# Six small embedding fields looked up on TensorE instead of gathered, in a three-layer field-interaction kernel

## The chip, the core and the metric

The kernel runs on one core of a Trainium2 chip. The metric is the device time of one execution in microseconds. A profiled execution has its own time, and the trace of it a span, which is a little shorter; both are told below.

## What is computed

512 samples have 32 fields each. For every sample, one row of 16 numbers is taken from the table of each field (tables of 1000 to 125000 rows), which gives e (512 x 32 x 16). Three layers follow, and a small MLP:

```python
x0 = e; xk = x0
for W in (W0, W1, W2):                 # W: (32, hk, 64); hk = 32, 64, 64
    xk = relu(einsum('bmd,bhd,mhk->bkd', x0, xk, W))
    outs.append(sum(xk, axis=2))       # (512, 64)
h = concatenate([outs..., dense_ctx], axis=1)      # 208 wide
y = relu(relu(h @ W_top1 + b1) @ W_top2 + b2) @ W_top3
```

All in float32. Six of the tables, those of fields 8, 9, 10, 19, 20 and 23, have 1000 rows.

## The kernel before, in words

**Units.** The 512 samples are cut into nine units (line 18): two small ones of 32 samples, then seven full ones of 64. A unit's x0 has 32 fields and, as columns, its samples times 16 (512 columns in a small unit, 1024 in a full one).

**From ids to x0.** DVE adds the ids to the first row of each table (lines 655 to 658). GpSimd gathers: one indirect DMA fetches one row per partition, so a small unit takes 8 and a full unit 16 (`gather`, line 355). The gathers of a unit go into `gath[p % 2]`. PE transposes them (`transpose_x0`, line 702), ACT copies the result out of PSUM and stores it to a scratch tensor in DRAM with two DMAs (`copy_x0`, line 478). SP's queue then loads x0 several times over, shifted by fields, with every row repeated for four partitions (`load_shifts`, line 290): 16 chunks of 128 partitions, twelve in a buffer of the unit's parity (`x0sh_own`) and four in a shared one, besides `x0rep` and `x0far` for layer 0. A load into a buffer waits until layer 2 of the unit that had it is through on PE (`p2_used`).

**The layers.** Layer 0: DVE multiplies four chunks by `x0rep` (line 605), PE multiplies them by the weights. Layer 1: DVE multiplies 16 chunks, two to an instruction, by the spread result of layer 0 into a ring of five slots (line 618), and PE accumulates over them. Layer 2: the same 16 chunks times the result of layer 1, in place; DVE does most of them (`dve_chunks`, lines 214 and 634, the first ones by halves at 629), GpSimd some (`pool_chunks`, lines 208 and 392): chunks 8 and 9 of a small unit, 2, 3, 8 and 9 of a full one. ACT takes the results out of PSUM (lines 431 and 442), and GpSimd adds up over the 16 columns of a sample (`sum_z`, line 370).

**The order.** Every engine's order is written out by hand. On DVE and PE: layer 1 of unit p, layer 0 of unit p + 1, layer 2 of unit p. The transposes of a later unit stand inside PE's layer 2: unit 2's before the sixth group of unit 0, unit 3's inside layer 1 of unit 2, all others before the second group of the unit two before. GpSimd's loop (line 399) spreads the gathers over four places in a unit's layer 1 and one after its layer 2; `before, after` in line 400 has their numbers, and 8 gathers of unit 2 are issued ahead of the loop. Behind the gathers of layer 1 comes GpSimd's own layer 2.

**The beginning.** SP queues ids, row bases, the identity, w0 in two parts, w1, w2 and the MLP's weights (lines 309 to 324), and then waits for the store of unit 0's x0. PE transposes unit 0 as soon as its gathers have landed, and issues 32 matmuls of the identity until DVE has the first products (`keep_busy(32, ...)`, line 828; they are instructions of line 700).

## Time and profile before

| what | value |
|---|---|
| device time, median of 3 runs | 343.04 us (342.26 to 343.22) |
| time of the profiled execution | 345.76 us |
| its span in the trace | 344.0 us |

Engines in the rows: PE is TensorE (PEld its weight loads), DVE VectorE, ACT ScalarE, POOL GpSimd, SP the sync engine with its DMA queue; a q behind the name is the engine's queue, which issues DMAs. `L693` is line 693 of the kernel. In a timeline, a row has the start, the duration, engine, line and operation, what it writes from what, how many were merged, and in brackets the idle time before it with what ended it. Names of tiles stand without their numbers (`acc`, `x_ps`). "issue" is time in which the engine waited for nothing that the profile shows. PEclk is the granted clock as a share of 2.4 GHz.

### The profile page before, as it was taken

To read this page: it belongs to the slowest core of one execution; us is meant where nothing else is said; L and a number is where in the kernel's file an instruction comes from. 1 tells how busy PE (TensorE), PEld (TensorE's weight loads), DVE (VectorE), ACT (ScalarE), POOL (GpSimd) and SP (SyncE) were. 2 spreads that over 40 slices of the span, in tenths; PEclk is the share of its full clock that TensorE was granted. 3 is DMA by queue.
4 is the path that set the end of the run, shared out by engine and by line. 5 is a ranking of instruction groups with operands and counts; after the bars stand their busy time and mean duration, and the time that the engine had idled before them with its cause. 6 is when DMAs were issued, how large, how long until landed. Compare 5 with 4: busy or idle time off the path is not lost.

```text
span 344.0 us, 4493 instructions
## 1 busy us (share of the span) xinstructions
PE 306.9 (89%) x1766; PEld 147.6 (43%) x1766; DVE 291.4 (85%) x169; ACT 93.8 (27%) x183; POOL 234.2 (68%) x246
## 2 busy tenths in 40 slices
PE   0197689697967999999999999999999999999997
PEld 0194456263323335643334346533343364443246
DVE  2008699899959999799999999999999989996960
ACT  1001330530163011821082115510541137005112
POOL 4777775787749977498789876887795105910940
PEclk9998989898988899999999999999999999999999
DMA  6569667995695699177937991479649931400000
GB/s 209 148 196 366 178 249 234 409 394 183 195 401 239 236 403 406 49 263 277 412 140 236 410 410 37 183 258 391 263 109 416 422 131 63 183 0 2 0 0 2
DMA packets 23791, 78.27 MB, mean 228 GB/s; under 512 B 11509, under 2 KB 16121, under 8 KB 18522
## 3 DMA queue, kind: packets, MB, share of 16 engines
q1 hardware_dynamic: 12466, 75.35, 56.7%
q10 hardware_dynamic: 7208, 1.58, 2.3%
q0 software_dynamic: 4096, 1.06, 2.3%
q8 instruction: 14, 0.23, 0.3%
q14 instruction: 7, 0.06, 0.0%
HBM read 76.40 MB, written 1.57 MB: 227 GB/s over the span
## 4 chain that ended last, share of the span: by engine, by line
PE 41%; DMA 18%; POOL 14%; DVE 12%; issue 10%; ACT 2%; SPq 2%; ACTq 0%; DVEq 0%; POOLq 0%
PE acc L693 30%; POOL gath L359 12%; DMA x0far<-x_scratch 6%; DMA gath<-table,rows_sb 5%; DVE x0sh_own L634 5%; DMA x0sh_own<-x_scratch 4%; PE x_ps L693 3%; DVE x0sh_shared L634 3%; DMA x_scratch<-x_t 3%; DVE ring L618 3%; PE aux L815 2%; ACT x_ps L431 2%; PE aux L714 1%; POOL relu_z L368 1%; DVE x0sh_shared L629 1%
## 5 line engine op out<-in xcount | busy, mean ns | idle before, releaser
L693 PE MATMUL acc<-ring,w_sb 128*64 128x512 f32 (+1 forms) x720 | 150.2, 568 | 11.6 <-DVE ring L605 9.7
L359 POOL DMA_INDIRECT gath<-table,rows_sb x128 | 122.2, 954 | 42.8 <-issue 32.5
L618 DVE TENSOR_TENSOR ring<-x0sh_own,x_ps 128x2048 f32<-128x2048 f32 (+1 forms) x54 | 106.6, 2040 | 0.0
L693 PEld LDWEIGHTS acc<-ring,w_sb 128*64 128x64 f32 x720 | 62.6, 143 | 90.3 <-issue 64.0
L392 POOL TENSOR_TENSOR x0sh_own<-x0sh_own,x_sb 128x1024 f32<-128x1024 f32 (+1 forms) x34 | 75.4, 2253 | 35.2 <-ACT x_sb L431 35.1
L693 PE MATMUL acc<-x0sh_own,w_sb 128*64 128x512 f32 (+1 forms) x384 | 75.6, 541 | 0.3 <-DVE x0sh_own L634 0.3
L634 DVE TENSOR_TENSOR x0sh_own<-x0sh_own,x_ps 128x2048 f32<-128x2048 f32 (+1 forms) x36 | 68.1, 1952 | 0.0
L605 DVE TENSOR_TENSOR ring<-x0sh_own,aux 128x2048 f32<-128x2048 f32 (+1 forms) x18 | 36.4, 2044 | 27.3 <-DMA x0sh_own<-x_scratch 19.1
L431 ACT ACTIVATE x_ps<-acc 64x512 f32<-64x512 f32 (+1 forms) x70 | 36.9, 527 | 76.2 <-PE acc L693 58.7
L693 PEld LDWEIGHTS acc<-x0sh_own,w_sb 128*64 128x64 f32 x384 | 26.8, 137 | 42.5 <-issue 35.2
L618 DVE TENSOR_TENSOR ring<-x0sh_shared,x_ps 128x2048 f32<-128x2048 f32 (+1 forms) x18 | 36.0, 2040 | 0.0
L368 POOL TENSOR_TENSOR relu_z<-relu_z 128x128 f32<-128x128 f32 (+2 forms) x48 | 26.2, 545 | 7.7 <-ACT relu_z L442 5.7
L693 PE MATMUL acc<-x0sh_shared,w_sb 128*64 128x512 f32 (+1 forms) x128 | 28.8, 568 | 0.0
L714 PE MATMUL aux<-ident,gath 128*64 128x128 f32 x64 | 6.8, 328 | 22.2 <-DMA gath<-table,rows_sb 22.2
L442 ACT ACTIVATE relu_z<-acc 128x512 f32<-128x512 f32 (+1 forms) x26 | 14.3, 548 | 42.3 <-PE acc L693 41.7
L634 DVE TENSOR_TENSOR x0sh_shared<-x0sh_shared,x_ps 128x2048 f32<-128x2048 f32 (+1 forms) x11 | 20.6, 1892 | 2.8 <-ACT x_ps L431 2.8
L431 ACT ACTIVATE x_sb<-relu_z 64x512 f32<-64x512 f32 (+1 forms) x36 | 20.9, 582 | 1.3
L629 DVE TENSOR_TENSOR x0sh_shared<-x0sh_shared,x_ps 128x1024 f32<-128x1024 f32 (+1 forms) x16 | 16.8, 1082 | 3.6 <-ACT x_ps L431 3.6
L714 PEld LDWEIGHTS aux<-ident,gath 128*64 128x64 f32 x64 | 4.8, 160 | 26.6 <-issue 15.8
L495 ACT ACTIVATE aux<-x0rep 128x512 f32<-128x512 f32 x16 | 9.0, 592 | 26.1 <-DMA x0rep<-x_scratch 26.0
L693 PEld LDWEIGHTS acc<-x0sh_shared,w_sb 128*64 128x64 f32 x128 | 11.2, 148 | 8.0 <-issue 4.4
L700 PE MATMUL acc<-ident 128*128 128x128 f32 x78 | 11.8, 321 | 0.0
(53 smaller groups left out, 127.3 us busy)
## 6 DMA issues: line engine op xcount, KB each, us to landing
x0sh_own<-x_scratch SPq DMA_DIRECT2D x14, 2048.0 KB, 14.5
x0sh_own<-x_scratch SPq DMA_DIRECT2D x18, 1024.0 KB, 8.3
x0sh_shared<-x_scratch SPq DMA_DIRECT2D x7, 2048.0 KB, 7.8
x0rep<-x_scratch SPq DMA_DIRECT2D x7, 512.0 KB
gath<-table,rows_sb POOLq DMA_INDIRECT x128
x0sh_own<-x_scratch SPq DMA_DIRECT2D x4, 512.0 KB, 5.3
x0sh_shared<-x_scratch SPq DMA_DIRECT2D x2, 1024.0 KB, 9.0
w_sb<-w SPq DMA_DIRECT2D x2, 512.0 KB, 6.4
```

The source lines that it names most:

```text
L359: pool.indirect_dma_start(out=gath[p % 2][:, D * jj:D * jj + D], out_offset=None, in_=table, in_offset=bass.IndirectOffsetOnAxis(ap=rows_s ...
L368: nc.gpsimd.tensor_tensor(out, a, b, ALU.add).then_inc(then, 1)
L392: nc.gpsimd.tensor_tensor(chunk, chunk, x2_sb[:, 0:width(p)], ALU.mult).then_inc(p2_pool, 1)
L431: last = nc.scalar.activation(x[64 * half:64 * half + 64, step * t:step * t + n], src[64 * t:64 * t + 64, 0:n], ACT.Relu)
L442: nc.scalar.activation(relu_z[l][:, 0:n], src[:, 0:n], ACT.Relu).then_inc(acc_read, 1)
L605: nc.vector.tensor_tensor(ring_slot(p, turn), x0_chunks(p, GC * n, GC), over(aux, p, GC), ALU.mult).then_inc(ring_ready, 1)
L618: nc.vector.tensor_tensor(by_tile(ring_slot(p, turn), p), by_tile(x0_chunks(p, GC * g, GC), p), over_tiles(x1_ps, p, GC), ALU.mult).then_i ...
L629: nc.vector.tensor_tensor(half, half, x2_half, ALU.mult).then_inc(p2_dve, 1)
L634: nc.vector.tensor_tensor(chunk, chunk, over_tiles(x2_ps, p, n), ALU.mult).then_inc(p2_dve, 1)
L693: last = nc.tensor.matmul(to[64 * t:64 * t + 64, 0:n], w, prod[:, n * t:n * t + n], start=start, stop=stop)
L700: nc.tensor.matmul(to[:, 0:P], ident[:], ident[:], start=True, stop=True)
L714: last = nc.tensor.matmul(x0_ps(p)[64 * t:64 * t + 64, P * jh:P * jh + P], gath[p % 2][:, P * jh + 64 * t:P * jh + 64 * t + 64], ident[:], ...
```

## The change

The fields are reordered on the host so that the six 1000-row fields come last (the weights of the layers are permuted to match). For the seven full units, these six fields are no longer gathered:

- SP loads, ahead of ident and w0, three replicated pieces of their ids (448 samples times two fields, the same row to all 128 partitions), a constant tile `look`, and the six tables as 125 partitions of six 512-byte runs (a run is eight rows).
- DVE takes the lower three bits of the ids (`take_lo`), makes for each field a 0/1 matrix of 125 runs x 448 samples (`take_run`); PE multiplies the table by it (`find_run`), which picks each sample's run; DVE blanks all but the sample's row of the run (`take_row`); PE folds the 128 partitions to 16 and gathers the six fields in one PSUM tile (`find_row`). ACT copies this tile out and stores it into the scratch rows of all seven full units (`store_looked`).
- A full unit then takes 13 gathers, not 16 (`FJ_MAX = M // 4 + UPPER`, with `UPPER` 5), stored in three DMAs. The unused columns of `gath` are cleared once.
- The numbers of gathers in GpSimd's loop change: 5 of unit 2 ahead of the loop, `(3, 2, 2, 1)` and then 3 for unit 0, `(3, 3, 2, 2)` and 3 for all others. Unit 3's transposes move into layer 2 of unit 1, unit 2's from the sixth to the fourth group of unit 0.
- GpSimd takes chunks 2, 3, 8 and 9 of layer 2 in the small units too, and DVE one instruction less there.
- w2 and the MLP's weights are queued behind unit 0's x0; ACT and PE wait for the MLP's at unit 1, PE for w2 before layer 2 of unit 0.
- 6 warming matmuls instead of 32. The sum of w0 on DVE comes behind the lookup.

Scratch space of the lookup lies in the halves of `x0sh_own` that small units don't use; SP waits for the store of the looked-up fields before it loads unit 2.

```diff
+LOOKED = (8, 9, 10, 19, 20, 23)
+UPPER = (M // 2 - LOOK) // 2
+FJ_MAX = M // 4 + UPPER
+FJS = tuple(M * n // P if n < 64 else FJ_MAX for n in UNITS)
...
         def pool_chunks(p):
 
-            if p < SMALL:
-                return 8, 9
             return (2, 3, 8, 9, 11) if p >= NU - 2 else (2, 3, 8, 9)
...
+            sp.dma_start(look_sb, look).then_inc(look_in, 16)
+            for j in range(0, LOOK, 2):
+                src = bass.AP(ids_late.tensor, LATE * j, [[0, P], [1, 2 * LATE]])
+                sp.dma_start(late_sb[:, LATE * j:LATE * j + 2 * LATE], src).then_inc(late_in[j // 2], 16)
+            src = bass.AP(table.tensor, (table.shape[0] - LOOK * LOOK_ROWS) * D, [[P, LOOK_P], [LOOK_ROWS * D, LOOK], [1, P]])
+            sp.dma_start(tab_sb.rearrange("p (f r) -> p f r", r=P), src).then_inc(tab_in, 16)
...
-            gather(8)
+            gather(5)
             for p in range(NU):
-                before, after = {0: ((2, 2, 2, 2), 0), 1: ((4, 4, 3, 3), 6)}.get(p, ((3, 3, 3, 3), 4))
+                before, after = ((3, 2, 2, 1) if p == 0 else (3, 3, 2, 2)), 3
...
+            for j in range(LOOK):
+                take_lo(j)
+            dve.wait_ge(look_in, 16)
+            take_run(0)
+            take_row(0)
+            dve.wait_ge(gathered[0], gathered_until(0))
+            take_run(1)
+            for j in range(2, LOOK):
+                take_run(j)
+                take_row(j - 1)
+            take_row(LOOK - 1)
             dve.wait_ge(w0_in, 16)
             dve.wait_ge(w0b_in, 16)
             nc.vector.tensor_tensor(w0_sb[:], w0_sb[:], w0_bwd_sb, ALU.add).then_inc(w0_sym, 1)
...
+            def find_run(j):
+                pe.wait_ge(hot_ready, j + 1)
+                if j >= 3:
+                    pe.wait_ge(picked_ready, j - 2)
+                nc.tensor.matmul(run_ps[j % 3], tab_sb[:, P * j:P * j + P], hot[j % 3], start=True, stop=True).then_inc(run_ready, 1)
+            def find_row(j):
+                pe.wait_ge(picked_ready, j + 1)
+                at = D * (LOOK - 1 - j)
+                nc.tensor.matmul(looked_ps, look_sb[:, at:at + LOOK * D], picked_sb[j % 2], start=(j == 0),
+                                 stop=(j == LOOK - 1)).then_inc(field_done, 1)
+            pe.wait_ge(look_in, 16)
+            pe.wait_ge(tab_in, 16)
             pe.wait_ge(ident_in, 16)
+            pe.wait_ge(gath_cleared, 1)
+            find_run(0)
+            find_row(0)
             transpose_x0(0)
-            keep_busy(32, acc[1])
+            find_run(1)
+            for j in range(2, LOOK):
+                find_run(j)
+                find_row(j - 1)
+            find_row(LOOK - 1)
+            keep_busy(6, acc[1])
             pe.wait_ge(w0_sym, 1)
             layer0(0)
...
-                    if p == 2 and g == 1:
-                        transpose_x0(3)
...
-                    if p + 2 < NU and p != 1 and n == (1 if p else 5):
+                    if p + 2 < NU and n == (1 if p else 3):
                         transpose_x0(p + 2)
```

## Rows read from the trace of the kernel before

**Rows 1.** The page's head and its engine totals: busy us, share, instructions.

```profile
span 344.0 us, 4493 instructions
PE 306.9 (89%) x1766; PEld 147.6 (43%) x1766; DVE 291.4 (85%) x169; ACT 93.8 (27%) x183; POOL 234.2 (68%) x246
```

**Rows 2.** Waits of DVE and PE: for whom, us in total, times, longest.

```profile
DVE ring L605 <- DMA x0sh_own<-x_scratch: 19.1, 4, 17.8
DVE ring L605 <- issue: 8.1, 3, 3.9
DVE x0sh_shared L629 <- ACT x_ps L431: 3.6, 3, 2.0
...
PE aux L714 <- DMA gath<-table,rows_sb: 22.2, 6, 15.8
```

**Rows 3.** Timeline of DVE alone, layer 0, 1 and 2 products.

```profile
25.04 2.52 DVE L605 TENSOR_TENSOR ring<-x0sh_own,aux 128x1024 f32<-128x1024 f32 x2 [17.81 <-DMA x0sh_own<-x_scratch]
...
30.14 6.87 DVE L618 TENSOR_TENSOR ring<-x0sh_own,x_ps 128x1024 f32<-128x1024 f32 x6
...
42.16 1.22 DVE L605 TENSOR_TENSOR ring<-x0sh_own,aux 128x1024 f32<-128x1024 f32 x1 [2.88 <-issue]
...
47.37 5.74 DVE L634 TENSOR_TENSOR x0sh_own<-x0sh_own,x_ps 128x1024 f32<-128x1024 f32 x5
...
63.45 2.29 DVE L605 TENSOR_TENSOR ring<-x0sh_own,aux 128x2048 f32<-128x2048 f32 x1 [1.29 <-issue]
...
76.19 13.27 DVE L618 TENSOR_TENSOR ring<-x0sh_own,x_ps 128x2048 f32<-128x2048 f32 x6
...
97.77 2.29 DVE L605 TENSOR_TENSOR ring<-x0sh_own,aux 128x2048 f32<-128x2048 f32 x1 [3.92 <-issue]
...
153.41 13.27 DVE L618 TENSOR_TENSOR ring<-x0sh_own,x_ps 128x2048 f32<-128x2048 f32 x6
...
188.65 13.27 DVE L618 TENSOR_TENSOR ring<-x0sh_own,x_ps 128x2048 f32<-128x2048 f32 x6
```

**Rows 4.** Timeline of PE alone: transposes, warming matmuls, layer 2.

```profile
15.82 0.70 PE L714 MATMUL aux<-ident,gath 128*64 128x128 f32 x4 [15.82 <-DMA gath<-table,rows_sb]
16.45 9.79 PE L700 MATMUL acc<-ident 128*128 128x128 f32 x64
...
83.05 1.12 PE L714 MATMUL aux<-ident,gath 128*64 128x128 f32 x8 [2.37 <-DMA gath<-table,rows_sb]
...
110.52 1.12 PE L714 MATMUL aux<-ident,gath 128*64 128x128 f32 x8 [2.52 <-DMA gath<-table,rows_sb]
...
114.24 10.47 PE L693 MATMUL acc<-x0sh_own,w_sb 128*64 128x512 f32 x48
```

**Rows 5.** Busy times in four stretches; last three: PEclk, DMA share, GB/s.

```profile
3.00:13.00 10.00, 0.00 (x0) 0.00 (x0) 1.39 (x4) 0.00 (x0) 7.12 (x7) 1.00 0.94 290
13.00:16.00 3.00, 0.18 (x2) 0.21 (x4) 0.00 (x0) 0.00 (x0) 2.08 (x4) 1.00 0.10 15
34.00:37.00 3.00, 3.00 (x26) 2.32 (x24) 3.00 (x4) 0.00 (x0) 2.33 (x5) 0.81 0.10 20
83.00:86.50 3.50, 3.45 (x16) 1.70 (x18) 3.50 (x2) 0.38 (x1) 2.59 (x4) 0.53 0.34 62
```

**Rows 6.** Groups of POOL by shape: busy us, mean ns, idle before and releasers.

```profile
L359 POOL DMA_INDIRECT gath<-table,rows_sb x128 | 122.2, 954 | 42.8 <-issue 32.5 <-DVE ring L618 4.3 <-DVE rows_sb L658 3.6
...
L392 POOL TENSOR_TENSOR x0sh_own<-x0sh_own,x_sb 128x512 f32<-128x512 f32 x4 | 5.0, 1286 | 0.0
```

**Rows 7.** Timeline of the beginning: the sum of w0 and the gather beside it.

```profile
6.28 0.96 DVE L664 TENSOR_TENSOR w_sb<-w_sb,x_sb 128x768 f32<-128x768 f32 x1 [2.25 <-DMA x_sb<-w_bwd]
...
6.72 1.33 POOL L359 DMA_INDIRECT gath<-table,rows_sb  x1 [0.30 <-issue]
```

**Rows 8.** The chain that ended last: start, us, what; a store and a gather.

```profile
31.11 5.30 DMA x_scratch<-x_t
...
104.56 5.92 DMA gath<-table,rows_sb
```

More of the change, by code:

```diff
@@ L34 @@
 SLOT = ROWS * PAIR
-FJ_MAX = M // 2
-FJS = tuple(M * n // P for n in UNITS)
+LOOKED = (8, 9, 10, 19, 20, 23)
+FIELDS = tuple(f for f in range(M) if f not in LOOKED) + LOOKED
+LOOK = len(LOOKED)
+LOOK_ROWS = 1000
+RUN = P // D
+LOOK_P = LOOK_ROWS // RUN
+UPPER = (M // 2 - LOOK) // 2
+FJ_MAX = M // 4 + UPPER
+FJS = tuple(M * n // P if n < 64 else FJ_MAX for n in UNITS)
+LATE = sum(UNITS[SMALL:])
 H1 = 512
@@ L314, in _ @@
             sp.dma_start(w1_sb[:], w1).then_inc(w1_in, 16)
+            wait_stored(0)
+            load_rep(0)
+            load_own(0, 0)
+            load_far(0)
+            for g in range(1, NL - 1):
+                load_own(0, g)
+            load_shared(0)
             sp.dma_start(w2_sb[:], w2).then_inc(w2_in, 16)
@@ L901, in gather_places, with look_arrays @@
     sample = P * i + at + part % n
-    field = (P // n) * 8 * (jj // 8) + 8 * (part // n) + jj % 8
-    return sample, field
+    lower = 8 * (part // n) + jj
+    if u < SMALL:
+        return sample, lower
+    return sample, np.where(jj < 8, lower, M // 2 + UPPER * (part // n) + jj - 8)
+def look_arrays():
+    part = np.arange(P)
+    fold = np.zeros((P, (2 * LOOK - 1) * D + 2), np.float32)
+    fold[part, (LOOK - 1) * D + part % D] = 1.0
+    fold[:, -2] = RUN * part
+    fold[:, -1] = part // D
+    return fold
 def kernel(**inputs):
@@ L910 @@
     fwd, bwd, used_fwd, used_bwd = layer0_rows()
-    w0 = np.asarray(inputs["L0_rec_W0"]).reshape(M * M, K)
-    ids = np.asarray(inputs["ids"])
-    tables = [np.asarray(inputs[f"tbl_{f}"]) for f in range(M)]
+    order = np.array(FIELDS)
+    w0 = np.asarray(inputs["L0_rec_W0"])[order][:, order].reshape(M * M, K)
+    ids = np.asarray(inputs["ids"])[:, order]
+    tables = [np.asarray(inputs[f"tbl_{f}"]) for f in FIELDS]
     first_row = np.cumsum([0] + [t.shape[0] for t in tables])[:M].astype(np.int32)
```

119 lines of the change are left out of this document (90 added, 29 removed).

## The prediction

> **What bounds the kernel now.** I read the engine totals of the page first [rows 1]: VectorE (DVE) is busy 291.4 of 344.0 us, TensorE (PE) 306.9, GpSimd (POOL) 234.2. No engine is full, so the question is when each of them stands still. The waits view answers for DVE and PE [rows 2], the timeline of DVE says where [rows 3], that of PE who was late [rows 4].
>
> From 153.41 to 188.65 DVE goes from the first layer-1 product of unit 4 to that of unit 5 without a gap: 35.2 us a full unit is DVE's own work. From there on the kernel is bound by DVE, and a change that leaves DVE's 16 + 4 + 12 chunks of a full unit alone gains nothing there but gaps. The gaps of DVE lie earlier: it starts at 25.04, waits 2.88 at 42.16, 1.29 at 63.45 and 3.92 at 97.77 for x0 (8.1 in three waits "issue"; the three short DMA waits behind them are 19.1 - 17.8 = 1.3 together), and three times for ACT, 3.6 in all, 2.0 the longest [rows 2, 3]. The last kind is PE being late. PE waits for gathers six times, 22.2 us; without the first, 15.8, that leaves 6.4, of which 2.37 at 83.05 and 2.52 at 110.52 [rows 2, 4]. After the first of these the granted clock is 0.53 over 83 to 86.5 [rows 5], mostly the 1.2 GHz level, after PE had idled.
>
> So the middle of the kernel hangs on POOL's gathers. One gather takes 0.954 us [rows 6], with 0.30 of "issue" before the next [rows 7]: 1.25 each, 20.0 us for the 16 of a full unit.
>
> **The change, part by part.**
>
> *Gathers.* 13 instead of 16 per full unit is 3 x 1.25 = 3.75 us less of POOL in each, and it lets the order be moved: unit 3 is now gathered within unit 1's layer 1 and unit 4 within unit 2's, and the transposes of unit 3 go from layer 1 of unit 2 (83.05) to layer 2 of unit 1 (some 73). This is what closes the gap at 97.77: unit 3's x0 gets stored some 7 us earlier.
>
> *Layer 2 of units 0 and 1.* POOL takes chunks 2 and 3 too, 1.286 us each [rows 6]; DVE loses one pair instruction a unit, 5.74 / 5 = 1.15 us [rows 3]. DVE is in line there, so twice -1.15. POOL pays 2.6 us a unit; it lies behind the next unit's first products.
>
> *Lookup on PE.* 12 matmuls over 448 columns, two before unit 0's transposes, ten after. Nearest row: the warming matmuls that they replace, 64 instructions of 128 columns in 9.79 us [rows 4], 0.153 each; times 448/128 and two instructions a matmul, 1.07. Ten are 10.7 us, from 16.5 to 27.2, then six warming ones (1.8): PE is free at 29.0 instead of 26.2. Bounds: 3.8 us for the ten by the 512-column row (48 in 10.47, half of the array's columns each), 12.3 by the first transposes (four of 128 columns in 0.70).
>
> *Lookup on DVE.* 18 instructions of 448 columns. From the one of 768 columns at 0.96 us [rows 7], 0.56 each; 0.96 is the upper end. The six masks run while loads come in; the other twelve alternate with PE, which is slower. The sum of w0, which ran at 6.28, now follows them: layer 0 of unit 0 starts near 27.5, not 25.04, and layer 1 of unit 0 near 32.9, not 30.14: +2.8 by PE. This is hidden by what comes next: layer 1, 9.1 us long (30.14 to the wait before 42.16), takes to 42.0, and unit 1's data is not there before 45.2 (below), a cover of 3.2.
>
> *POOL beside it.* The gather beside the w0 sum took 1.33 instead of 0.954 [rows 6, 7]. Five instructions with both inputs in SBUF run while unit 1 is gathered: 5 x 0.38 = 1.9 us later (0 to 2.8). Covered by the same wait.
>
> *Loads ahead of unit 0.* SP now queues 0.09 MB of constants, 1.38 MB of replicated ids and 0.38 MB of table ahead of ident, w0 and w1; w2 and the MLP weights (1.55 MB) go behind unit 0's x0. Before, 3 to 13 us moved 290 GB/s and 13 to 16 was nearly empty (share 0.10) [rows 5]. Through the table there are 1.93 MB, 0.12 of it moved by 3 us: 1.81 / 0.29 = 6.2, so it lands at 9.2. Then a matmul, a DVE step, a matmul (1.07 + 0.56 + 1.07, with handovers 3.0 to 3.9) end by 13.1; the transposes wait for their gathers until 15.82 [rows 4] anyway. Cost nothing, hidden by 2.7 us; if that cover is gone, all of it goes one for one into the start.
>
> The row has only loads over 16, 80 or 128 partitions, at 290 GB/s together. The table goes to 125. The Trainium skill (DMA: Bandwidth & Descriptors, section "Why a DMA increments its semaphore by 16 and not by 1") says that such a copy uses the largest number of engines up to 16 that divides the slowest dimension, which is 5 here; no row here shows it. By it the table would take 16/5 as long, an estimate of 4.2 us for 1.3, land near 12.1, and the sum would be up to 0.5 us worse.
>
> *w2 and MLP weights behind unit 0's x0.* Before, DMA fell idle at 34 (share 0.10 from 34 to 37 [rows 5]), and only then did the store of unit 1's x0, 5.30 us under way [rows 8], end; its loads started at 36.4, and DVE's product came at 42.16. Now 1.55 MB / 0.29 = 5.3 us more stand in the same queue, to 39.3. Unit 1's loads start 2.9 later, **+3.0** on layer 0 of unit 1. Bounds 0 (they slip into gaps) and 5.3.
>
> *ACT and SP.* ACT has one copy and one store more near 35, where it waits. Full units store in three DMAs for two, 0.4 us more to issue, before loads that wait for buffers. SP's wait for the looked-up rows comes at unit 2's loads, some 20 us after their store. Nothing each, bounds 0 to 0.4.
>
> *New wait on PE.* The transposes of unit 3 stand in front of PE's layer 2 of unit 1. POOL is through with unit 0 near 52 (unit 1's layer 0 ends on DVE near 48, and its z sum follows); 13 gathers are 16.3 us, the sums between them some 3, so the last is issued near 70.4, an estimate. There DMA is full with unit 2's loads, and a gather issued like that (104.56) took 5.92 to land [rows 8]: 76.3. PE gets there some 4 us after unit 2's last layer-0 product (69.2), near 73.3, and stands 3.0 us, with layer 2 of unit 1 queued behind it, then runs at half clock as after 83.05. DVE still has ring slots, but the end of PE's layer 1 of unit 2 is late. A 2.52 stall at 110.52 cost DVE 2.0 later; here PE has a small unit's slack, so I take **+1.5**, bounds 0 and 3.0.
>
> *Sum, along DVE*, against the profiled execution (span 344.0 of 345.76 us; the median of the runs, 343.04, is 2.7 lower, and I take the differences off the median):
>
> - layer 0 of unit 1: +3.0; layer 2 of unit 0: -1.15, so +1.85.
> - layer 0 of unit 2 (63.45): the store of unit 2 follows PE's layer 2 of unit 0 and its transposes moved two groups ahead; the 1.29 gap takes most of the delay up, leaving +1.0.
> - layer 2 of unit 1: -1.15, so -0.15 at 76.19.
> - gap at 97.77: -3.92 and some 0.5 of the 1.3 of DMA waits, so -4.6.
> - new wait on PE: +1.5, so -3.1.
> - the 2.0 us wait (PE late after 110.52): gone, so -5.1; unit 4 is gathered by 98, well before PE asks at some 104.
> - the two other waits for ACT, 3.6 - 2.0 = 1.6 together, come later; the three smaller gather waits of PE, 1.5 together, go: -1.0, so -6.1.
>
> 343.04 - 6.1 = **336.9 us**.
>
> **Rivals.**
>
> 1. *Everything is covered.* The weights slip into gaps and the last gather of unit 3 lands in time: without the +3.0 and the +1.5, less 1.9 that unit 2's own chain keeps, -8.7 and 334.3. With unit 2 stored 1.5 us earlier too, 332.8. For it: DMA share 0.10 in 13 to 16 and 34 to 37. Against it: the store of unit 1, which needed 5.30 us in a full queue [rows 8], and the gather that needed 5.92.
> 2. *The lookup is the bound of the start*: the ten matmuls and their steps run one after another, 1.07 + 0.56 + 1.07 and three handovers of 0.2 = 3.3 us a field, or 16.5 for five, ending at 33 and not 27.2. That is 5.8 more; 3.2 of it is covered by the wait for unit 1: -6.1 + 2.6 = -3.5, 339.5, and 341 with the matmuls at the first transposes' pace (1.6 more). The order written (field j+1's first matmul ahead of field j's second) speaks against it.
> 3. *No gain: POOL is not what was short.* If x0 of unit 3 is late for another reason (its loads wait for buffers of unit 1), the 4.4 at 97.77 stays, and with it most of the 2.0: 343.04 - 6.1 + 4.4 + 1.6 = 342.9. Against it: PE waited for the gather itself at 83.05.
> 4. *Slower: the replicated ids come in slowly.* One row goes to 128 partitions. At a quarter of 290 GB/s the 1.38 MB take 19.0 us for 4.7, 14.3 more; ident is in the same queue behind them, so unit 0's transposes come 14.3 - 2.7 = 11.6 later and the whole start with them: -6.1 + 11.6 = +5.5, 348.5. It decides from a landing of the table later than 9.2 + 2.7 + 6.1 = 18.0. Against it: unit 0's x0 is read four times over by its loads, too, and they are served.
>
> **How the numbers follow.** My sum 0.50, rival 1 0.21, rival 2 0.11, rival 3 0.06, rival 4 0.12. The time is that of the sum, 336.9. Its bounds: weights 0 to 5.3 for 3.0, PE wait 0 to 3.0 for 1.5, with some of each taken up: 334 to 340. The range of 8 in 10 takes in rival 1 to 332 and rival 2 to 341.5: 332 to 341.5. About 0.3%, 1 us, is what a measurement of this kernel tells from none. Faster by more: the sum and rivals 1 and 2, 0.82; the same: 0.06; slower: rival 4, 0.12.
>
> **What the profile would show.** Right: DVE's product at 97.77 follows its forerunner with no gap, and PE has no gather wait after the one of unit 3; DVE's busy time falls by 2.3 and rises by some 10 in the lookup; layer 0 of unit 1 begins near 45, after a longer DMA-bound stretch; the 35.2 us period stays. The step on PE's new wait is right if the transposes of unit 3, near 73, show some 3 us for gathers; wrong if none. The forecast is wrong if the first product of DVE comes after 31 (rivals 2 and 4; in 4 the masks are late, in 2 they are early and PE is busy), or if a new wait turns up in the steady period.

## The result, and the profile after

The changed kernel takes 346.12 us (median of 6 runs, 345.25 to 347.99) against 343.04: ratio 1.0102, 95% interval 1.0075 to 1.0130. It is slower by about 3 us, where 336.9 was forecast. Beside the experiments, on a second chip, it came out at 1.0101 (1.0060 to 1.0141). There the single runs of the kernel before spread from 339.5 to 346.9, and its profiled execution, 345.76, is one of the slower ones. So what follows goes by ratios over 6 to 12 runs each. Single profiles are used for the order of events; profiles of kernels that are alike up to a place can still differ by 1 us there.

Head and engine totals after [rows 1]; then the waits of DVE and of PE [rows 2]:

```profile
span 345.5 us, 4465 instructions
PE 309.3 (90%) x1738; PEld 144.2 (42%) x1738; DVE 300.3 (87%) x188; ACT 94.2 (27%) x184; POOL 219.8 (64%) x229
```

```profile
DVE ring L664 <- issue: 10.0, 2, 5.9
...
DVE x0sh_shared L688 <- ACT x_ps L473: 1.9, 3, 1.5
...
PE x_ps L933 <- DMA ident<-eye: 14.4, 1, 14.4
...
PE aux L816 <- DMA gath<-table,rows_sb: 3.8, 2, 2.4
```

POOL's work fell by 14, as intended. PE's waits for gathers fell too: before, they were 22.2 in all, of which the first, 15.8, has become the wait for ident; the others were 6.4 and are 3.8. But DVE's waits "issue" did not fall: three of 8.1 became two of 10.0. The timeline of DVE [rows 3] has them ahead of units 1 and 2:

```profile
28.44 2.40 DVE L664 TENSOR_TENSOR ring<-x0sh_own,aux 128x1024 f32<-128x1024 f32 x2
...
48.42 1.22 DVE L664 TENSOR_TENSOR ring<-x0sh_own,aux 128x1024 f32<-128x1024 f32 x1 [5.88 <-issue]
...
71.18 2.29 DVE L664 TENSOR_TENSOR ring<-x0sh_own,aux 128x2048 f32<-128x2048 f32 x1 [4.08 <-issue]
...
101.06 2.29 DVE L664 TENSOR_TENSOR ring<-x0sh_own,aux 128x2048 f32<-128x2048 f32 x1
...
142.78 2.40 DVE L688 TENSOR_TENSOR x0sh_shared<-x0sh_shared,x_ps 128x1024 f32<-128x1024 f32 x2 [1.51 <-ACT x_ps L473]
```

| layer 0 of unit | before | after | difference | forecast |
|---|---|---|---|---|
| 0 | 25.04 | 28.44 | +3.4 | +2.5, covered |
| 1 | 42.16 | 48.42 | +6.3 | +3.0 |
| 2 | 63.45 | 71.18 | +7.7 | +1.0 |
| 3 | 97.77 | 101.06 | +3.3 | -4.1 |

(The last forecast is the sum's -0.15 less the gap of 3.92.) From unit 2 to unit 3 the change wins 4.4, and the gap of 3.92 is gone; the terms of the sum gave 5.1 there. But it had lost 7.7 by unit 2, where 1.0 was expected. Behind unit 3 the two profiles come closer once more: layer 1 of unit 4 begins at 156.08 instead of 153.41 (+2.7), and the spans are 345.5 and 344.0 (+1.5). From that point to the end, the 15 profiles of kernels with the change's order take 189.4 to 189.8, and the two with the old order (before, and e5 below) 190.5 to 190.6; the later waits for ACT are this difference. So whatever else tells these kernels apart has happened before unit 4.

The chain of waits [rows 8] shows where the start was lost (columns: start, us, what); below it is the issue of unit 1's store:

```profile
3.56 0.38 SPq L350
3.99 10.25 DMA ident<-eye
...
30.19 4.00 SPq L368
...
36.33 6.50 issue
42.83 3.20 DMA x0rep<-x_scratch
```

```profile
33.99 0.37 ACTq L529 DMA_DIRECT2D x_scratch<-x_t  x1
```

First ident, queued behind the table (L350), takes 10.25 to land. Then SP is still issuing w2 and the MLP's weights (L363 to L372) until 36.3, and the store of unit 1's x0, issued on ACT at 33.99 and 34.38, lets the loads that read it start only at 42.83. From the second issue that is 8.5 us, where the store had taken 5.30. On PE [rows 4]:

```profile
14.44 1.83 PE L933 MATMUL x_ps<-x0sh_own 125*128 125x448 f32 x2 [14.44 <-DMA ident<-eye]
...
18.78 0.70 PE L816 MATMUL aux<-ident,gath 128*64 128x128 f32 x4
...
32.26 0.39 PE L816 MATMUL aux<-ident,gath 128*64 128x128 f32 x4
...
83.23 0.66 PE L816 MATMUL aux<-ident,gath 128*64 128x128 f32 x8 [1.40 <-DMA gath<-table,rows_sb]
...
113.01 0.71 PE L816 MATMUL aux<-ident,gath 128*64 128x128 f32 x8 [2.40 <-DMA gath<-table,rows_sb]
```

Unit 0's transposes are at 18.78 instead of 15.82, unit 1's at 32.26; those of units 3 and 4 still wait for gathers.

### The profile page after: what moved, and what is told of

Its sections match the earlier page's. It is cut to its first block, busy times and chain, and to the rows that moved or that the text cites. A ratio compares the mean times of both kernels' runs of the same rounds, so it can differ in the third digit from the quotient of the medians.

```text
span 345.5 us, 4465 instructions
## 1 busy us (share of the span) xinstructions
PE 309.3 (90%) x1738; PEld 144.2 (42%) x1738; DVE 300.3 (87%) x188; ACT 94.2 (27%) x184; POOL 219.8 (64%) x229
## 4 chain that ended last, share of the span: by engine, by line
PE 59%; DMA 13%; DVE 10%; issue 8%; SPq 5%; ACT 3%; ACTq 1%; POOL 0%; DVEq 0%; POOLq 0%
PE acc L795 46%; DMA x_scratch<-x_t 4%; DVE ring L664 4%; PE x_ps L795 3%; DMA ident<-eye 3%; DMA x0far<-x_scratch 3%; PE aux L917 2%; DVE ring L677 2%; DMA x0rep<-x_scratch 2%; DVE x0sh_shared L693 2%; DMA gath<-table,rows_sb 2%; ACT x_ps L473 2%; SPq L327 1%; DVE x0sh_own L693 1%; PE acc L846 1%
## 5 line engine op out<-in xcount | busy, mean ns | idle before, releaser
L795 PE MATMUL acc<-ring,w_sb 128*64 128x512 f32 (+1 forms) x720 | 148.7, 566 | 13.8 <-DVE ring L664 11.5
L401 POOL DMA_INDIRECT gath<-table,rows_sb x107 | 102.7, 960 | 32.5 <-issue 25.4
L434 POOL TENSOR_TENSOR x0sh_own<-x0sh_own,x_sb 128x1024 f32<-128x1024 f32 (+1 forms) x38 | 80.4, 2154 | 49.4 <-ACT x_sb L473 49.4
L693 DVE TENSOR_TENSOR x0sh_own<-x0sh_own,x_ps 128x2048 f32<-128x2048 f32 (+1 forms) x34 | 65.9, 1998 | 0.0
L795 PE MATMUL acc<-x0sh_shared,w_sb 128*64 128x512 f32 (+1 forms) x128 | 29.7, 581 | 0.0
L933 PE MATMUL x_ps<-x0sh_own 125*128 125x448 f32 x12 | 7.3, 713 | 14.4 <-DMA ident<-eye 14.4
L427 POOL TENSOR_TENSOR x0far<-x0far 128x128 f32<-128x128 f32 (+1 forms) x8 | 3.6, 451 | 17.1 <-DMA x0far<-x_scratch 10.8
L748 DVE SCALAR_TENSOR_TENSOR x0sh_own<-x0sh_own,x_ps 128x448 f32<-128x448 int32 x6 | 4.1, 679 | 8.9 <-PE x_ps L933 8.9
```

What stands on the lines that cost most here:

```text
L401: pool.indirect_dma_start(out=gath[p % 2][:, D * jj:D * jj + D], out_offset=None, in_=table, in_offset=bass.IndirectOffsetOnAxis(ap=rows_s ...
L434: nc.gpsimd.tensor_tensor(chunk, chunk, x2_sb[:, 0:width(p)], ALU.mult).then_inc(p2_pool, 1)
L693: nc.vector.tensor_tensor(chunk, chunk, over_tiles(x2_ps, p, n), ALU.mult).then_inc(p2_dve, 1)
L795: last = nc.tensor.matmul(to[64 * t:64 * t + 64, 0:n], w, prod[:, n * t:n * t + n], start=start, stop=stop)
L933: nc.tensor.matmul(run_ps[j % 3], tab_sb[:, P * j:P * j + P], hot[j % 3], start=True, stop=True).then_inc(run_ready, 1)
```

## The experiments

Every ratio is to the kernel before on the same chip. Two kernels are called different where their intervals do not meet.

### The two loads that stand in front

Table in two loads (e1), the MLP's weights behind unit 1's loads (e2), both (e3):

```diff
-            sp.dma_start(tab_sb.rearrange(...), src).then_inc(tab_in, 16)
+            for a, n in ((0, 112), (112, LOOK_P - 112)):
+                src = bass.AP(table.tensor, ... + P * a, [[P, n], [LOOK_ROWS * D, LOOK], [1, P]])
+                sp.dma_start(tab_sb[a:a + n, :].rearrange(...), src).then_inc(tab_in, 16)
...
-            pe.wait_ge(tab_in, 16)
+            pe.wait_ge(tab_in, 32)
```

```diff
+            wait_stored(1)
+            load_rep(1)
...
             sp.dma_start(wt1_sb[:, 0, :], w_top1[0:2 * K, :]).then_inc(mlp_in, 16)
...
-            wait_stored(1)
-            load_rep(1)
...
             for p in range(NU - 1):
                 load_shared(p + 1)
```

> The load of the table is cut in two, partitions 0 to 111 and 112 to 124; nothing else is changed. Three theories. Queue: both delays of the start come from loads standing ahead of more urgent ones, the table ahead of ident (+3.0 at the first transposes) and the weights ahead of unit 1's x0 (+3.3). Lookup: the start is as long as the alternation of DVE and PE over the six fields, wherever ident lands. Gathers: what is won early is lost again where unit 3's and unit 4's x0 wait for POOL. Queue expects: ident lands before 11 us instead of 14.24, the first transposes run at 15.8 to 16.5 instead of 18.78, the first product of DVE comes near 25.4 instead of 28.44, that of unit 1 near 45.4 instead of 48.42, and the time is some 3 lower than the changed kernel's 346.1, near 343. Lookup expects the first product of DVE to stay at 28.0 to 28.5 and the time at 346. Gathers expects unit 1's product near 45.4, a gap of 1 to 3 ahead of unit 3's (none in the changed kernel), and 345.

> The eight loads of w2's followers (the MLP's weights and the dense inputs, eight issues) go behind unit 1's own loads instead of ahead of them; w2 stays. Queue expects: the first product of DVE unchanged at 28.4, the store of unit 1 landing near 39.5 instead of 42.83, the first product of unit 1 near 45.1 instead of 48.42, and the time some 3 lower than 346.1, near 343. Lookup says nothing of it. Gathers expects the same up to unit 2 and then a gap of 1 to 3 ahead of unit 3's first product, and 345. Against all: if the store of unit 1 is slow because it is written while unit 0's x0 is read, and not because of the weights, it lands at 42 to 43 as now, and the time stays at 346.

> Both edits together: table in two loads, MLP's weights behind unit 1's loads. Queue expects the sum of the two, since both lie on the same path: first product of DVE near 25.4, that of unit 1 near 42.2 (48.42 in the changed kernel, 42.16 before), and a time near 340, below both kernels. Gathers expects the same at unit 1, then a gap of 3 or more ahead of unit 3's first product, since that unit's gathers and its store come no earlier, and a time of 342 to 343.

Measured: e1 1.0010 (0.9974 to 1.0047), e2 1.0009 (0.9964 to 1.0053), e3 0.9995 (0.9964 to 1.0027). Each alone takes the loss of 1% away; together they are not told apart from either alone. DVE's first products of units 1, 2 and 3 in e2, then in e3:

```profile
44.49 2.42 DVE L664 TENSOR_TENSOR ring<-x0sh_own,aux 128x1024 f32<-128x1024 f32 x2 [2.48 <-issue]
66.20 2.29 DVE L664 TENSOR_TENSOR ring<-x0sh_own,aux 128x2048 f32<-128x2048 f32 x1 [3.39 <-issue]
...
95.71 4.48 DVE L664 TENSOR_TENSOR ring<-x0sh_own,aux 128x2048 f32<-128x2048 f32 x2
```

```profile
43.22 1.22 DVE L665 TENSOR_TENSOR ring<-x0sh_own,aux 128x1024 f32<-128x1024 f32 x1 [3.43 <-issue]
...
65.07 2.29 DVE L665 TENSOR_TENSOR ring<-x0sh_own,aux 128x2048 f32<-128x2048 f32 x1 [2.94 <-issue]
...
95.81 2.29 DVE L665 TENSOR_TENSOR ring<-x0sh_own,aux 128x2048 f32<-128x2048 f32 x1 [0.77 <-issue]
```

In these profiles the weights cost 3.9 at unit 1's product (48.42 to 44.49), the table 1.3 more (44.49 to 43.22). Three more profiles have the weights and the table where the changed kernel has them (a2, e11 and e14, below): there unit 1's product is at 47.40 to 47.66, so the weights cost 2.9 to 3.9. At unit 3 the 1.3 of the table are lost again in a gap of 0.77: the theory "Gathers" is right there, and "Queue" up to unit 2. In e1 alone the first product came at 26.61, but unit 1's at 47.34, like those three: with the weights ahead of it, an earlier start is not seen at unit 1 in that profile. Why e1's time fell all the same, its one profile (346.49, the slowest of its ten runs) does not tell.

What the weights do is seen in all 17 profiles of this document. From the first issue of unit 1's store on ACT to the loads that wait for it, it took 8.3 to 9.3 us in the seven with the weights right ahead of these loads (8.84 in the changed kernel), and 4.2 to 7.0 in the ten others (5.72 before).

The weights alone, in the kernel before (e5; the same move as in the change):

```diff
             sp.dma_start(w1_sb[:], w1).then_inc(w1_in, 16)
+
+            wait_stored(0)
+            load_rep(0)
...
+            load_shared(0)
             sp.dma_start(w2_sb[:], w2).then_inc(w2_in, 16)
             sp.dma_start(wt1_sb[:, 0, :], w_top1[0:2 * K, :]).then_inc(mlp_in, 16)
...
-            wait_stored(0)
-            load_rep(0)
...
-            load_shared(0)
             wait_stored(1)
...
-            act.wait_ge(mlp_in, 8 * 16)
             for p in range(NU):
                 i, q = mlp_stage(p)
+                if p == 1:
+                    act.wait_ge(mlp_in, 8 * 16)
...
-            pe.wait_ge(w2_in, 16)
-            pe.wait_ge(mlp_in, 8 * 16)
...
+                if p == 0:
+                    pe.wait_ge(w2_in, 16)
```

> The kernel before, with one part of the change alone: the loads of w2 and of the MLP's weights go from ahead of unit 0's x0 to behind it, with the waits for them moved as in the change. Queue expects the store of unit 1 to land 3 to 4 later than before (36.4), the first product of unit 1 near 45.2 instead of 42.16, unit 2's near 66.5 instead of 63.45; since unit 3's x0 was late in the kernel before anyway, the gap of 3.92 ahead of its product shrinks to about 1, and the time is 0 to 1 higher than before. If every delay of the start passes one to one to the end, 3 higher. If the weights slip into gaps of the queue, unit 1's product stays within 0.5 of 42.16 and the time is that of before.

> The changed kernel itself, unaltered, beside the next three on one chip, so that their times have it as a measure. Queue and Gathers both expect it about 3 above the kernel before, as in its first six runs (346.1 against 343.0).

Measured: 1.0122 (1.0077 to 1.0168), as slow as the whole change (1.0101 in a2). DVE at units 1, 2 and 3 and at layer 1 of unit 4, then PE ahead of that:

```profile
46.10 2.52 DVE L606 TENSOR_TENSOR ring<-x0sh_own,aux 128x1024 f32<-128x1024 f32 x2 [6.50 <-issue]
66.85 2.29 DVE L606 TENSOR_TENSOR ring<-x0sh_own,aux 128x2048 f32<-128x2048 f32 x1 [1.20 <-issue]
...
97.13 2.28 DVE L606 TENSOR_TENSOR ring<-x0sh_own,aux 128x2048 f32<-128x2048 f32 x1
...
154.80 13.27 DVE L619 TENSOR_TENSOR ring<-x0sh_own,x_ps 128x2048 f32<-128x2048 f32 x6
```

```profile
110.75 1.12 PE L715 MATMUL aux<-ident,gath 128*64 128x128 f32 x8 [4.29 <-DMA gath<-table,rows_sb]
```

The delay is 3.9 at unit 1 and still 3.4 at unit 2, and unit 2's gap is 1.20 with the delay as it was 1.29 without: a gap whose end hangs on the late event takes nothing up. The gap of 3.92 at unit 3 did swallow it in this profile (97.13 against 97.77), as expected. But it comes back one unit later: PE waits 4.29 for unit 4's gathers, where it had waited 2.52 [rows 4], and layer 1 of unit 4 begins at 154.80 instead of 153.41 [rows 3], 1.4 later. The spans, 345.3 and 344.0, differ by the same.

The table: is it what queues behind it, or itself (e14, on the changed kernel)?

```diff
+            sp.dma_start(ident[:], eye).then_inc(ident_in, 16)
             src = bass.AP(table.tensor, ...
             sp.dma_start(tab_sb.rearrange("p (f r) -> p f r", r=P), src).then_inc(tab_in, 16)
-            sp.dma_start(ident[:], eye).then_inc(ident_in, 16)
```

> The changed kernel with one line moved: ident is loaded ahead of the table instead of behind it; the table stays one load of 125 partitions and the weights stay where the change has them. If the table hurts by what is queued behind it, ident lands before 9, PE's first lookup matmul runs at 9.5 to 11 instead of 14.44, the first transposes at 15.8 to 16.5, and the time is that of the table in two loads, 1.5 to 2.5 below the changed kernel's 346.4. If it hurts by landing late itself, PE's first matmul waits for the table until 13 or later, the transposes stay near 18, and the time at 346.

Measured: 1.0114 (1.0072 to 1.0156), no better. PE, then SP's queue:

```profile
14.06 1.83 PE L933 MATMUL x_ps<-x0sh_own 125*128 125x448 f32 x2 [14.06 <-DMA x0sh_own<-table]
...
18.39 0.70 PE L816 MATMUL aux<-ident,gath 128*64 128x128 f32 x4
```

```profile
3.56 0.43 SPq L349 DMA_DIRECT2D ident<-eye  x1
4.04 0.41 SPq L351 DMA_DIRECT2D x0sh_own<-table  x1
4.50 4.73 SPq L352 DMA_DIRECT2D w_sb<-w_fwd  x1
```

PE now waits for the table, issued at 4.04 and landed at 14.06. The "Queue" reading of the table was wrong: it is late itself, and it holds up the next issue on SP besides. In two loads it had landed earlier: in the seven profiles with it so, PE's first matmul of the lookup runs at 11.06 to 12.66, and none of them waits for the table last (five wait for ident, two for DVE).

A rival is that the table was late only for the 1.4 MB of ids queued ahead of it. Busy times over 6 to 10 us (the last three figures are PEclk, DMA share and GB/s), in the changed kernel and in e6 with the table in two loads:

```profile
6.00:10.00 4.00, 0.00 (x0) 0.00 (x0) 2.95 (x6) 0.00 (x0) 2.89 (x4) 1.00 0.75 269
```

```profile
6.00:10.00 4.00, 0.00 (x0) 0.00 (x0) 2.34 (x5) 0.00 (x0) 3.09 (x4) 1.00 1.06 328
```

In one load the DMA engines were not full while the table was under way (share 0.75, and 0.41 from 9 to 10); in two loads they were. So the ids explain a part of the 10.0 us, and the single load at least 1.4 to 3.0 (14.06 against 12.66 and 11.06).

### GpSimd's order and the three gathers

Two gathers ahead on top of e3 (e6), and on the changed kernel alone (e11); chunks 2 and 3 back to DVE on top of e3 (e7); three more gathers per full unit on top of e6 (e10):

```diff
-                before, after = ((3, 2, 2, 1) if p == 0 else (3, 3, 2, 2)), 3
+                before, after = ((3, 2, 2, 3) if p == 0 else (3, 3, 2, 2)), 3
```

```diff
         def pool_chunks(p):
+            if p < SMALL:
+                return 8, 9
...
         def dve_chunks(p):
+            if p < SMALL:
+                return ((14, 2), (0, 2), (2, 2), (4, 2), (6, 2), (10, 2))
```

```diff
+MORE = 3
...
+        def gathers(u):
+
+            return FJS[u] + (MORE if u >= SMALL else 0)
...
-            ahead = [(p, jj) for p in range(NU) for jj in range(FJS[p])]
+            ahead = [(p, jj) for p in range(NU) for jj in range(gathers(p))]
...
-            gather(5)
+            gather(8)
...
-                before, after = ((3, 2, 2, 3) if p == 0 else (3, 3, 2, 2)), 3
+                before, after = ((3, 2, 2, 3) if p == 0 else (4, 4, 3, 2)), 3
```

> On top of the table in two loads and the weights behind unit 1's loads: GpSimd takes two more gathers in unit 0's layer 1, where it stood idle for 2.3 to 4.4 ahead of unit 1's far product, so that from there on it is two gathers ahead. Gathers expects the last gather of unit 3 to be issued 2.5 earlier and its transposes without the wait of 0.90, the first product of unit 3 without the gap of 0.77, unit 4's transposes without the wait of 1.58, and a time 0.5 to 2 below the 342.8 of the kernel without it. Queue expects no difference of more than 0.5 in the time: unit 3's x0 hangs on DVE's and PE's products of unit 2 and on a store and loads in a full queue, not on the last gather.

> The changed kernel with the two gathers ahead alone; table and weights as in the change. Gathers expects PE's waits at the transposes of units 3 and 4 (1.40 and 2.40) to be gone and the time 1 to 2 lower than the changed kernel's 346.4. Queue expects the time the same within 0.5, since the start is as late as ever and DVE had no gap ahead of unit 3.

> On top of the same two edits: chunks 2 and 3 of layer 2 go back from GpSimd to DVE for units 0 and 1, as in the kernel before; this undoes the part that was to win 1.15 per small unit. If DVE is in line there, the time rises by 1 to 2.3 over the 342.8 without the edit. If units 1 and 2 wait for their data there (3.43 and 2.94 of gap ahead of them), DVE has the room, GpSimd is 2.5 earlier in each small unit, and the time is the same or falls by up to 1; then the part wins nothing in the changed kernel, and the gaps ahead of units 1 and 2 shrink by about 1.1 each.

> The kernel with the table in two loads, the weights behind unit 1 and two gathers ahead (340.7), with three gathers more in every full unit, into columns of the gathered tile that are zero otherwise and whose transposed rows are not stored: 16 gathers a unit, as before, in the new order, and all the rest as it was. It undoes the saving of 3.75 of GpSimd per full unit alone. Gathers expects PE's waits for gathers at units 3 and 4 to come back, 2 to 5 together, a gap of 2 or more ahead of unit 3's product, and 342 to 344. If the three gathers were never short, since GpSimd is busy for 219 of 338, the time stays within 0.5 of 340.7; then the time came from the order and the lookup bought nothing.

Measured: e6 0.9924 (0.9889 to 0.9959), 340.73 us, faster than both kernels; e11 1.0034 (1.0002 to 1.0065), whose interval just meets that of a2; e7 0.9987 (0.9949 to 1.0025); e10 1.0026 (0.9991 to 1.0060). In e6 and e11 PE's waits list no gather at all; in e10 they do (waits of PE, then its transposes of units 3 and 4):

```profile
PE aux L823 <- DMA gath<-table,rows_sb: 4.5, 3, 2.8
```

```profile
80.19 0.66 PE L823 MATMUL aux<-ident,gath 128*64 128x128 f32 x8 [2.82 <-DMA gath<-table,rows_sb]
...
109.53 0.66 PE L823 MATMUL aux<-ident,gath 128*64 128x128 f32 x8 [1.21 <-DMA gath<-table,rows_sb]
```

So the gathers were short: three more a unit cost 1.0% (1.0026 - 0.9924), 3.5 us. Their order in the change left two waits, and these go when two more gathers are issued in unit 0's layer 1, so that POOL is two ahead from there on: 0.9924 (e6) against 0.9995 (e3). In e7 DVE's product of unit 1 is followed by 10.80 of work instead of 9.77 to the next layer 1, and the gap ahead of unit 2 is the smaller for it, 1.85 where e3 has 2.94:

```profile
65.59 2.29 DVE L669 TENSOR_TENSOR ring<-x0sh_own,aux 128x2048 f32<-128x2048 f32 x1 [1.85 <-issue]
```

There the part that was to win 1.15 a unit only lengthens a wait. In the time, e7 and e3 are not told apart; the whole loss of 2.3 would have put e7 near 1.006, outside its interval, and the loss of one 1.15 cannot be ruled out.

### What the lookup itself costs

Without the lookup: on the changed kernel (e4), with the weights first (e9, on e8), and on e6 (e13). These three leave out the replicated ids, the table and the steps on DVE and PE; the six fields are zeros.

```diff
-            for j in range(LOOK):
-                take_lo(j)
...
-            take_row(LOOK - 1)
+            nc.vector.memset(looked_ps, 0.0).then_inc(field_done, LOOK)
...
-            find_run(0)
-            find_row(0)
             transpose_x0(0)
...
-            keep_busy(6, acc[1])
+            keep_busy(32, acc[1])
```

e8 is e6 with the place of the weights as before the change; e12 is e6 with the sum of w0 early:

```diff
             sp.dma_start(w1_sb[:], w1).then_inc(w1_in, 16)
-
-            wait_stored(0)
-            load_rep(0)
...
-            load_shared(0)
             sp.dma_start(w2_sb[:], w2).then_inc(w2_in, 16)
             sp.dma_start(wt1_sb[:, 0, :], w_top1[0:2 * K, :]).then_inc(mlp_in, 16)
...
+
+            wait_stored(0)
+            load_rep(0)
...
+            load_shared(0)
```

```diff
             take_row(0)
+            dve.wait_ge(w0_in, 16)
+            dve.wait_ge(w0b_in, 16)
+            nc.vector.tensor_tensor(w0_sb[:], w0_sb[:], w0_bwd_sb, ALU.add).then_inc(w0_sym, 1)
             dve.wait_ge(gathered[0], gathered_until(0))
...
-            dve.wait_ge(w0_in, 16)
-            dve.wait_ge(w0b_in, 16)
-            nc.vector.tensor_tensor(w0_sb[:], w0_sb[:], w0_bwd_sb, ALU.add).then_inc(w0_sym, 1)
...
-            keep_busy(6, acc[1])
```

> The lookup is left out: the replicated ids and the table are not loaded, DVE and PE do none of the lookup's steps, and the six looked-up fields of the full units are zeros; PE keeps the 32 warming matmuls of the kernel before. The 13 gathers per full unit, their order, the stores and all the rest are the changed kernel's. It prices the lookup and its loads together. Queue expects the first transposes at 15.8, the first product of DVE near 25 and that of unit 1 near 45 (the weights are still ahead of its loads), and a time near 343, no better than the split table by more than 0.5. Lookup expects it to be better than the split table by 2 to 3. Gathers expects a gap ahead of unit 3's product, and 345.

> On top of the table in two loads and the two gathers ahead: w2 and the MLP's weights stand behind w1, ahead of unit 0's x0, where the kernel before has them; so this move is undone altogether. With the table in two loads the queue has room there: over 13 to 22 us the share of DMA was 0.41, 0.25 and 0.43 with the weights behind unit 1's loads. Queue expects the first product of DVE unchanged near 26.4, the store of unit 1 landing 1 earlier than 37.44, unit 1's product near 42.3 instead of 43.29, unit 2's near 63.5 instead of 64.86, and a time near 340, 0.5 to 1.3 lower than with the weights behind unit 1 (340.7). If w0, w1 or unit 0's gathers suffer from the fuller queue, the first product is 1 or more later and the time 341 to 342. If unit 3's chain of product, transposes, store and loads sets the pace (30.4 from unit 2's product to unit 3's), the gain at units 1 and 2 passes through and the time falls by the same 1.

> The kernel with the weights first, without the lookup: no replicated ids, no table, none of the lookup's steps on DVE and PE, 32 warming matmuls again, and zeros for the six fields of the full units. It prices the lookup when nothing queues behind it. If the start is covered by the wait for unit 1, as the prediction has it (2.8 against a cover of 3.2), the first product comes 1.3 to 1.5 earlier (25.0) and the time is the same within 0.5. If the start has no cover because unit 1's own transposes and store follow unit 0's products on PE, everything moves by 1.3 to 1.5, and so does the time, to 338.5 to 339.

> The same base kernel (340.7) without the lookup: no replicated ids, no table, no lookup steps, 32 warming matmuls, zeros for the six fields of the full units. It is the price of the whole lookup when neither the weights nor the table stand in the way of others. If the start is covered as the prediction has it: the first product 1.4 to 2.5 earlier, unit 1's transposes bounded by its gathers at 29.6 instead of 30.18, so unit 1's product only 0.6 earlier, and a time of 340 to 340.7. If the start passes through: unit 1's product 1.5 to 2.5 earlier, and a time of 338 to 339.

> On top of the table in two loads, the weights behind unit 1 and two gathers ahead (340.7): the sum of w0 on DVE moves from behind the lookup's last step to behind its first field, where DVE waits for unit 0's gathers, and the six warming matmuls behind the lookup on PE (1.34) go. If the lookup's tail is on the path, the first product of DVE comes 0.8 to 1.0 earlier (25.5), PE's layer 0 of unit 0 1.0 to 1.3 earlier (26.7 instead of 27.93), unit 1's transposes 0.5 to 0.7 earlier (bounded by the landing of that unit's gathers, near 29.6 in the kernel before), unit 1's product near 42.6, and the time 0.5 to 1 lower, near 340. If the start is covered, the time stays at 340.7.

Measured: e4 0.9958 (0.9925 to 0.9991); e8 0.9960 (0.9928 to 0.9993); e9 0.9846 (0.9793 to 0.9899), 337.83 us; e13 0.9900 (0.9864 to 0.9937); e12 0.9910 (0.9881 to 0.9939), 339.72 us, the lowest median of those that compute everything. PE's transposes of units 0 and 1 in e13, where the lookup is out, and DVE's product of unit 1:

```profile
15.21 0.69 PE L799 MATMUL aux<-ident,gath 128*64 128x128 f32 x4 [15.21 <-DMA gath<-table,rows_sb]
...
29.53 0.44 PE L799 MATMUL aux<-ident,gath 128*64 128x128 f32 x4 [0.82 <-DMA gath<-table,rows_sb]
```

```profile
40.86 1.22 DVE L659 TENSOR_TENSOR ring<-x0sh_own,aux 128x1024 f32<-128x1024 f32 x1 [2.05 <-ACT aux L549]
```

Against e6 (unit 1's product at 43.29) the lookup costs 2.4 there, 1.2 at the layer 1 that follows (52.47 against 51.30), and 1.7 at layer 1 of unit 3 (113.40 against 111.74). In e13 the transposes of unit 1 wait 0.82 for gathers, as they did in the kernel before, whose row is

```profile
29.55 0.44 PE L714 MATMUL aux<-ident,gath 128*64 128x128 f32 x4 [0.38 <-DMA gath<-table,rows_sb]
```

In the changed kernel (32.26) and in e6 (30.18) they wait for no gather, but for PE to be done with unit 0. So the start is not covered. In e4, with the weights still ahead of unit 1's loads, the first product is at 25.28 and unit 1's at 45.17, both as "Queue" had it. But "Queue" had e1 at 45.4 too, and it came at 47.34; the medians of e4 and e1 lie 2.8 apart, as "Lookup" had it, and their intervals overlap, so e4 does not decide between the two. In the time the intervals of e13 and e6 overlap too; e8 and e9 differ clearly, but there the weights ahead of unit 0 made its gathers late as well when the lookup's loads were in the queue:

```profile
19.29 0.69 PE L817 MATMUL aux<-ident,gath 128*64 128x128 f32 x4 [2.98 <-DMA gath<-table,rows_sb]
```

That refutes "room in the queue" at 13 to 22 us for the weights, and it is a reason for the change's moving them. Behind unit 1's loads they stand ahead of unit 2's instead. There unit 2's store, from its transposes on PE to its first load, took 5.1 to 8.1 us in seven profiles, five of them over 6.2; with the weights elsewhere it took 5.3 to 6.0 in eight (5.36 in the changed kernel). e12's profile shows no earlier product at unit 1 (43.31; its first lookup matmul came later, at 12.66), so its 339.72 is not told apart from e6's 340.73.

## Why the prediction was wrong

**The step that failed: the cover of the start.** The prediction let layer 0 of unit 0 be 2.5 late and hid it behind the wait for unit 1's data at 45.2. But unit 1's x0 is transposed by PE right after unit 0's products, so that date moves with the start: 32.26 after, against 29.55 before and 29.53 in e13, where those transposes still wait for gathers. Only that wait, 0.4 to 0.8, is cover. Sixteen of the 17 profiles say the same (e8 is left out, where the weights stand ahead of unit 0):

| kernels | first product of DVE | unit 1's transposes |
|---|---|---|
| no lookup (before, e4, e5, e9, e13) | 23.9 to 25.3 | 29.4 to 29.7 |
| lookup, table in two loads (e1, e3, e6, e7, e10, e12) | 25.6 to 26.6 | 29.7 to 30.7 |
| lookup, table in one load (after, a2, e2, e11, e14) | 27.6 to 28.5 | 31.6 to 32.3 |

The start and the weights then add up on unit 1's own chain. In the profiles before and after, its store is issued at 33.99 instead of 30.72 (+3.3) and takes 8.84 instead of 5.72 to its loads (+3.1), so the loads start 6.4 later and the product comes 6.3 later, where +3.0 was forecast.

That the first product was forecast 2.5 late and came 3.4 late is partly luck: with the table in two loads (e6) it is only 1.4 late. The other 2.0 are the table, which was priced at nothing.

**The second step: that the delay at unit 1 would mostly be taken up.** Unit 2's gap of 1.29 was to take it down to 1.0; it grew to 7.7. Unit 2's x0 hangs on the same chain: unit 1's products on PE, then unit 2's transposes, store and loads. These are, before and after:

```profile
52.53 0.61 PE L714 MATMUL aux<-ident,gath 128*64 128x128 f32 x8
```

```profile
56.38 0.51 SPq L281 DMA_DIRECT2D x0rep<-x_scratch  x1
```

```profile
57.35 0.62 PE L816 MATMUL aux<-ident,gath 128*64 128x128 f32 x8
```

```profile
62.71 0.51 SPq L315 DMA_DIRECT2D x0rep<-x_scratch  x1
```

The transposes are 4.8 later, so their place two groups ahead won some 1.4 of the 6.3. But the store to its first load takes 5.36 instead of 3.85, and from there to DVE's product it is 8.47 instead of 7.07. The first of these is not chance: it is 3.8 in the two profiles with the old store (before, e5) and 5.1 to 8.1 in the 15 with the change's, which has three DMAs and comes earlier. Which of the two costs it, no run shows. The prediction had put the third DMA at nothing, 0.4 at most.

In the sum: at unit 3 the forecast was -4.1 and +3.3 came, 7.4 worse. 3.3 of it arose by unit 1, 3.4 from there to unit 2, and 0.7 to unit 3. From unit 3 to the end it went as forecast (-2.0; -1.8 in the spans).

**The table.** It was forecast to land at 9.2, hidden by 2.7. e14 has it at 14.06, and PE's two lookup matmuls with it stand ahead of unit 0's transposes. The prediction took the 290 GB/s of loads of other shapes. By the Trainium skill (DMA: Bandwidth & Descriptors, section "Why a DMA increments its semaphore by 16 and not by 1") such a copy uses the largest number of engines up to 16 that divides its slowest dimension, which is 5 for 125 partitions. No run here shows the 5; the DMA share of 0.41 from 9 to 10 us agrees in direction, and the 1.4 to 3.0 or more that two loads win fit the estimate of 2.9 that the prediction had from the page, which put the landing near 12.1. That estimate too was too early for one load, and even in two loads PE could begin only at 11.06 to 12.66, with unit 0's transposes at 15.40 to 17.01 (e8 left out) where 15.82 was taken as kept.

**The weights.** +3.0 was forecast at unit 1, within 0 to 5.3. It is 3.9 in the kernel before (e5: 46.10 against 42.16) and 2.9 to 3.9 in the changed one. The term was right; what followed was not, and 3.4 of the 3.9 reached unit 2 in e5.

**Layer 2 of units 0 and 1**, -1.15 twice: no gain is seen in e7's time, and at unit 2 only the wait changed. Unit 1's part, where DVE's five instructions of 5.74 became four of 4.61, lies within the 4.4 won between units 2 and 3.

**The gap at 97.77** is closed: unit 3's product follows its forerunner at once. From unit 2's first product to unit 3's it is 29.9 (71.18 to 101.06) instead of 34.3, so -4.4, where the terms gave -5.1. e10 confirms that the gathers were short: 3.5 us for the three. Rival 3 falls. The two later waits for ACT are 0.4 together instead of 1.6: -1.2, where -1.0 was forecast.

**PE's wait for unit 3's gathers**: forecast 3.0 near 73; it is 1.40 at 83.23, the whole being later, and DVE's wait behind it is 0.41, where +1.5 was forecast. That unit 4 would be gathered by 98 was wrong. The last two gathers stand behind POOL's far product, which waited for its load:

```profile
104.82 0.46 POOL L427 TENSOR_TENSOR x0far<-x0far 128x128 f32<-128x128 f32 x1 [4.36 <-DMA x0far<-x_scratch]
```

So PE waited 2.40 and ACT made DVE wait 1.51. Two gathers ahead cure both (e6, e11).

**Rivals 2 and 4** are out: PE's matmuls of the lookup follow each other every 0.75 after the first few, so a field takes 1.5, not 3.3, and the replicated ids were in time, with the masks from 7.00 on. The slower case came by a mechanism that the prediction had priced and then covered. Of its signs, the first product (28.44, before 31), the closed gap and the period of 35.2 spoke for it. Unit 1's product (48.42, not near 45) and PE's gather wait after unit 3's spoke against it.

That the rest of the change has a gain is seen in e9: without the lookup, with the weights in their old place and two gathers ahead, it is worth 1.5%, 5.3 us (3.5 to 7.1 by the interval). The forecast that compares with this is not the 6.1 of the sum but rival 1's 8.7, which has neither the weights nor the new wait, and that is more than e9 shows. The full kernel, mended, keeps 0.8 to 0.9% (e6, e12).

## What to carry to other kernels

A wait covers a delay only if what ends it does not itself hang on what is late: follow the covering event back to its own start before writing "hidden". Price a load by a row of its own shape, and ask of each load what stands behind it in the queue and who needs that first. And where a scarce engine is relieved, see that its first free time goes to the unit that waits next: here two more gathers issued in unit 0's layer 1 were worth some 0.7% (e3 to e6).
